# Second experts of a two-layer network: gate and up biases moved into the weights

**Profile.** The page is one execution under the profiler, slowest core; times in us unless marked ns, Lnnn a source line. Parts: engine busy times, 40 slices in busy tenths (PEclk is TensorE's granted clock), DMA queues, the critical chain, the costliest instruction groups (busy, mean ns, idle before and its releaser), DMA issues. The chain is left out here.

```text
span 1421.7 us, 26802 instructions
## 1 busy us (share of the span) xinstructions
PE 1231.5 (87%) x9363; PEld 704.4 (50%) x9363; DVE 1069.3 (75%) x2785; ACT 787.3 (55%) x1106; POOL 353.5 (25%) x343
## 2 busy tenths in 40 slices
PE   7999999999999999999997881277699599889993
PEld 4533444444444444444434551166256377778873
DVE  5588999999999999999972988533267555567565
ACT  5337878877878878777885550011155343244441
POOL 5410000000000000000001431675223325767552
PEclk9759999999999999999997995555799799899997
DMA  5714512212212211210110115383720001222244
GB/s 197 262 62 157 174 58 87 87 58 87 88 37 81 88 73 72 102 42 32 58 58 1 45 60 180 59 182 93 266 89 1 1 2 35 58 69 86 66 128 131
DMA packets 75021, 124.75 MB, mean 88 GB/s; under 512 B 11684, under 2 KB 46354, under 8 KB 74827
## 3 DMA queue, kind: packets, MB, share of 16 engines
q1 hardware_dynamic: 67787, 110.02, 22.7%
q0 software_dynamic: 7104, 13.02, 4.0%
HBM read 61.16 MB, written 66.29 MB: 90 GB/s over the span
## 5 line engine op out<-in xcount | busy, mean ns | idle before, releaser
L802 DVE TENSOR_REDUCE mx<-psum 128x1 f32<-128x512 f32 x1024 | 624.1, 680 | 37.9 <-PE psum L659 37.9
L758 ACT ACTIVATE probs<-psum 128x1024 f32<-128x1024 f32 x512 | 519.9, 1026 | 144.2 <-PE psum L676 144.2
L659 PE MATMUL psum<-akT,aqT 32*128 32x512 f32 x1024 | 387.5, 517 | 9.2 <-DVE mx L802 2.4
L695 PE MATMUL psum<-probs,vaug 128*32 128x256 f32 x4096 | 327.6, 398 | 0.1
L676 PE MATMUL psum<-aqT,akT 32*128 32x512 f32 x1024 | 260.7, 501 | 0.1
L659 PEld LDWEIGHTS psum<-akT,aqT 32*128 32x128 f32 x1024 | 179.0, 189 | 63.4 <-DVE mx L802 49.6
L676 PEld LDWEIGHTS psum<-aqT,akT 32*128 32x128 f32 x1024 | 97.2, 185 | 203.2 <-issue 184.7
L695 PEld LDWEIGHTS psum<-probs,vaug 128*32 128x32 f32 x4096 | 85.1, 109 | 124.3 <-ACT probs L758 59.8
L413 POOL TENSOR_TENSOR vaug<-vrows,bv_sb 128x256 f32<-128x256 f32 x16 | 11.5, 726 | 511.4 <-PE psum L695 511.4
L2089 POOL DMA_INDIRECT pair_rows<-yo,dest x78 | 77.6, 995 | 54.3 <-DVE dest L2588 40.7
L2080 POOL DMA_INDIRECT slot_rows<-slotrows,slot x64 | 62.2, 971 | 30.6 <-issue 15.4
(11 more groups left out here) (304 smaller groups left out, 1820.3 us busy)
## 6 DMA issues: line engine op xcount, KB each, us to landing
slot_rows<-pads SPq DMA_DIRECT2D x32, 585.0 KB
pick_rows<-zeros SPq DMA_DIRECT2D x48, 256.0 KB
yk<-pick_rows SPq DMA_DIRECT2D x8, 1536.0 KB, 6.8
aqT<-query_operands SPq DMA_DIRECT2D x16, 512.0 KB, 3.7
akT<-key_operands SPq DMA_DIRECT2D x16, 512.0 KB, 4.6
xg<-slot_rows SPq DMA_DIRECT2D x78, 65.0 KB
query_operands<-qhi SPq DMA_DIRECT2D x8, 512.0 KB
key_operands<-khi SPq DMA_DIRECT2D x8, 512.0 KB
```

The costliest lines, as they stand in the source:

```text
L659: last = e.matmul(bank[:], qT[g][r, i * P:(i + 1) * P], kT[g][r, c * 512:(c + 1) * 512], start=True, stop=True)
L695: last = e.matmul(ctxp[h * R:(h + 1) * R, q], vaug[g][:, kt, h, :], probs[:, (2 * k + h // 2) % SLOTS, h % 2, q], start=(kt == 0 and part ...
L758: a.activation(probs[:, n % SLOTS, :, :], scores[:, n % 2, :, :], ACT.Exp)\
L802: dve.reduce_max(mx[:, h, i, c:c + 1], bank[:], X_AXIS).then_inc(tp_free, 1)
```

**Timings so far.**

- time, median of 3 runs: 1424.55 us (1422.68 to 1428.94)
- profiled execution: its time / its span: 1423.5 us / 1421.7 us
- TensorE busy: 1231.5 us, 87%
- VectorE busy: 1069.3 us, 75%
- ScalarE busy: 787.3 us, 55%
- GpSimd busy: 353.5 us, 25%
- mean granted TensorE clock: 0.902 of full speed

**Computes.**

```python
x = x + _L1_ffn_ref(_layernorm(x, axis=-1), ...)

def _L1_ffn_ref(x, router_w, gate_w, gate_b, up_w, up_b, down_w, down_b):
    ...                                   # probs: softmax, the two largest, renormalised
    g = jnp.einsum('nd,edf->nef', xf, gate_w) + gate_b      # d = 128, e = 8, f = 256
    u = jnp.einsum('nd,edf->nef', xf, up_w) + up_b
    h = jax.nn.silu(g) * u
    expert_out = jnp.einsum('nef,efd->ned', h, down_w) + down_b
    y = jnp.einsum('ne,ned->nd', probs, expert_out)
```

**Change tried.** The bias product of gate and up leaves the tile loop. Instead the input gets + 1 as it is split into parts, and every expert's gate and up weights get a shift row added, the same for all 128 rows: (bias - column sum) / 128. The shift is computed in `pick_slots` for all eight experts: a product that spreads the biases (seven of them before the weights are awaited, into banks 1 to 7, the eighth when bank 1 has been copied), and one with a matrix of -1/128 on top, then a copy by ScalarE. The addition of the shift and the split into high and low parts are done expert by expert in the eight rounds of the first experts, by VectorE, ScalarE and VectorE; GpSimd splits nothing any more. The gate and up weights are loaded ahead of those of the first experts, the down weights behind them. The down bias keeps its product.

```diff
--- before.py
+++ after.py
@@ -1229,17 +1229,21 @@
         both2 = sb("bothk2", [E0, 2 * CAP])
         found = sb("found", [E0, CAP])
         keys, slotv = t["keys"], t["slotv"]
+        mean = sb("mean7", [P, P])
         own, turned = sem("p5_dve_steps"), sem("p5_turned")
+        mean_set, shift_done, shift_copied = (sem("p5_" + n) for n in ("mean_set", "shift_done", "shift_copied"))
+        w7 = t["w7"]
+        w7["gub"], w7["pick"] = sb("gub7", [E1, 2 * F1]), sb("pick7", [E1, E1, P])
         block = ctx.enter_context(nc.Block())
 
         @block.sync
         def _(sp):
 
+            t["w7"]["load"](sp)
             for g in range(WB5):
                 t["w5"]["load_up"](sp, g)
                 t["w5"]["load_down"](sp, g)
-
-            t["w7"]["load"](sp)
+            t["w7"]["load_down"](sp)
             for w in ("w8", "w9", "w10"):
                 load_weights(sp, t[w])
             for s in t["spent3"]:
@@ -1247,7 +1251,14 @@
 
         @block.gpsimd
         def _(pool):
-            t["w7"]["do_split"](pool)
+            pool.memset(mean[:], -1.0 / D).then_inc(mean_set, 1)
+
+        @block.scalar
+        def _(a):
+            for e in range(E1):
+                a.wait_ge(shift_done, e + 1)
+                a.activation(w7["shift"][:, e, :], ps[1 + e % 7][:], ACT.Copy).then_inc(shift_copied, 1)
+            a.wait_ge(shift_copied, E1)
 
         @block.vector
         def _(dve):
@@ -1276,6 +1287,21 @@
 
         @block.tensor
         def _(e):
+            e.wait_ge(mean_set, 1)
+            def bias_product(x):
+                e.matmul(ps[1 + x % 7][:], w7["pick"][:, x, :], w7["gub"][:], start=True, stop=False)
+
+            e.wait_ge(w7["biases_loaded"], 32)
+            for x in range(7):
+                bias_product(x)
+            e.wait_ge(w7["loaded"], 32)
+            for x in range(E1):
+                if x == 7:
+                    e.wait_ge(shift_copied, 1)
+                    bias_product(x)
+                e.matmul(ps[1 + x % 7][:], mean[:], w7["raw"][:, x, :, :].rearrange("p w f -> p (w f)"),
+                         start=False, stop=True).then_inc(shift_done, 1)
+            e.wait_ge(w7["down_loaded"], 16)
             e.wait_ge(own, t["pick_steps"] - 5)
             e.transpose(ps[0][0:CAP, 0:E0], found[:], t["ident"][0:E0, 0:E0]).then_inc(turned, 1)
 
@@ -1445,6 +1471,7 @@
                 a.activation(silu[:, g % 2, :], ps[2 + g % 2][0:I0, :], ACT.Silu).then_inc(sil, 1)
                 if g + 1 < NGR:
                     turned_rows(g + 1)
+                t["w7"]["high_part"](a, g)
 
         @block.vector
         def _(dve):
@@ -1486,7 +1513,12 @@
                     results(g - 1)
                 if g + 1 < NGR:
                     addresses(g + 1)
+                t["w7"]["add_shift"](dve, g)
+                if g:
+                    t["w7"]["low_part"](dve, g - 1)
             results(NGR - 1)
+            t["w7"]["low_part"](dve, NGR - 1)
+            dve.wait_ge(t["w7"]["split"], E1)
 
 
 H1, DH1 = 4, 32
@@ -1501,29 +1533,37 @@
     for n in ("high", "low"):
         w[n] = sb("gateup7" + n, [P, E1 * 2 * F1], F32R)
     w["down"] = sb("down7", [P, E1 * NF * D])
-    w["loaded"], w["split_high"], w["split"] = (sem("w7_" + n) for n in ("loaded", "high_parts", "low_parts"))
+    w["loaded"], w["biases_loaded"], w["down_loaded"], w["shifted"], w["split_high"], w["split"] = (
+        sem("w7_" + n) for n in ("loaded", "biases_loaded", "down_loaded", "shift_added", "high_parts", "low_parts"))
 
     def load(sp):
+        sp.dma_start(w["gub"][:], t["gub1"]).then_inc(w["biases_loaded"], 16)
+        sp.dma_start(w["pick"][:], t["pick8"]).then_inc(w["biases_loaded"], 16)
         for i, n in enumerate(("gate_w1", "up_w1")):
             sp.dma_start(w["raw"][:, :, i, :], t[n].rearrange("e d f -> d e f")).then_inc(w["loaded"], 16)
+
+    def load_down(sp):
         sp.dma_start(w["down"][:].rearrange("p (m d) -> p m d", d=D),
-                     t["down_w1"].rearrange("e (n p) d -> p (e n) d", p=P)).then_inc(w["loaded"], 16)
-
-    def split(pool):
-
-        pool.wait_ge(w["loaded"], 48)
-        raw = w["raw"][:].rearrange("p e w f -> p (e w f)")
-        HALF = E1 * F1
-        for i in range(2):
-            h = slice(i * HALF, (i + 1) * HALF)
-            pool.tensor_copy(w["high"][:, h], raw[:, h]).then_inc(w["split_high"], 1)
-        pool.wait_ge(w["split_high"], 2)
-        for i in range(2):
-            h = slice(i * HALF, (i + 1) * HALF)
-            pool.tensor_tensor(w["low"][:, h], raw[:, h], w["high"][:, h].bitcast(F32), ALU.subtract)\
-                .then_inc(w["split"], 1)
-        pool.wait_ge(w["split"], 2)
-    w["load"], w["do_split"] = load, split
+                     t["down_w1"].rearrange("e (n p) d -> p (e n) d", p=P)).then_inc(w["down_loaded"], 16)
+
+    def of_expert(buf, e):
+        return buf[:, e * 2 * F1:(e + 1) * 2 * F1]
+
+    def raw_of(e):
+        return w["raw"][:, e, :, :].rearrange("p w f -> p (w f)")
+
+    def add_shift(dve, e):
+        dve.tensor_tensor(raw_of(e), raw_of(e), w["shift"][:, e, :], ALU.add).then_inc(w["shifted"], 1)
+
+    def high_part(a, e):
+        a.wait_ge(w["shifted"], e + 1)
+        a.activation(of_expert(w["high"], e), raw_of(e), ACT.Copy).then_inc(w["split_high"], 1)
+
+    def low_part(dve, e):
+        dve.wait_ge(w["split_high"], e + 1)
+        dve.tensor_tensor(of_expert(w["low"], e), raw_of(e), of_expert(w["high"], e).bitcast(F32), ALU.subtract)\
+            .then_inc(w["split"], 1)
+    w["load"], w["load_down"], w["add_shift"], w["high_part"], w["low_part"] = load, load_down, add_shift, high_part, low_part
     return w
 
 
@@ -1918,7 +1958,7 @@
     return w
 
 
-BROW = 2 * F1 + D
+BROW = D
 
 
 def feed_and_experts(nc, t, sem, ps):
@@ -2278,8 +2318,7 @@
 
                     e.wait_ge(kown, (FIRST_LATE - 1) * KEY_STEPS + 1)
                 stand_alone(e)
-                e.matmul(bank, one2[:], brow[:, bass.ds(expert[n] * BROW, W)], start=True, stop=False)
-                e.matmul(bank, xh[:, n % 2, :], w_high[:, at], start=False, stop=False)
+                e.matmul(bank, xh[:, n % 2, :], w_high[:, at], start=True, stop=False)
                 e.matmul(bank, xl[:, n % 2, :], w_high[:, at], start=False, stop=False)
                 e.matmul(bank, xh[:, n % 2, :], w_low[:, at], start=False, stop=True).then_inc(up, 1)
 
@@ -2303,14 +2342,14 @@
                     e.wait_ge(xs, NC)
                 stand_alone(e)
                 bank = ps[6 + n % 2][:, 0:D]
-                e.matmul(bank, one2[:], brow[:, bass.ds(expert[n] * BROW + W, D)], start=True, stop=False)
+                e.matmul(bank, one2[:], brow[:, bass.ds(expert[n] * BROW, D)], start=True, stop=False)
                 for i in range(2):
                     last = e.matmul(bank, hidT[:, n % 2, i * P:(i + 1) * P],
                                     w_down[:, bass.ds(expert[n] * F1 + i * D, D)], start=False, stop=(i == 1))
                 last.then_inc(dn, 1)
 
             e.wait_ge(brow_in, 32)
-            e.wait_ge(t["w7"]["split"], 2)
+            e.wait_ge(t["w7"]["split"], E1)
             for n in range(2):
                 turn_tile(n)
             expert_of(0)
@@ -2394,7 +2433,7 @@
                 a.wait_ge(xturned, n + 1)
                 if n >= 2:
                     a.wait_ge(up, n - 1)
-                a.activation(xh[:, n % 2, :], ps[0][:, 0:P], ACT.Copy).then_inc(xhs, 1)
+                a.activation(xh[:, n % 2, :], ps[0][:, 0:P], ACT.Copy, bias=1.0).then_inc(xhs, 1)
 
             def silu(n):
                 a.wait_ge(up, n + 1)
@@ -2580,8 +2619,8 @@
                 dve.wait_ge(xhs, n + 1)
                 if n >= 2:
                     dve.wait_ge(up, n - 1)
-                dve.tensor_tensor(xl[:, n % 2, :], ps[0][:, 0:P], f32(xh[:, n % 2, :]), ALU.subtract)\
-                    .then_inc(xls, 1)
+                dve.scalar_tensor_tensor(out=xl[:, n % 2, :], in0=ps[0][:, 0:P], scalar=1.0, in1=f32(xh[:, n % 2, :]),
+                                         op0=ALU.add, op1=ALU.subtract).then_inc(xls, 1)
 
                 dve.wait_ge(xld[n % XB], 16 * (n // XB + 1))
                 d, (l, j) = n % (2 * YB), divmod(n, TPS)
@@ -2723,6 +2762,7 @@
         picked_rows(t, lambda n, shape: sb(n, shape, F32, c_rows), sem)
         with ExitStack() as c:
             t["w7"]["raw"] = sb("gateup7", [P, E1, 2, F1], F32, c)
+            t["w7"]["shift"] = t["XO"][:].rearrange("p (e k) d -> p e (k d)", e=E1)
             for n, dt in (("slotv", F32), ("tok", F32), ("full", F32), ("gidx", I32)):
                 t[n] = sb(n, [P, E0 // 2], dt, c)
             t["w5"] = pick_weights(t, lambda n, shape: sb(n, shape, F32, c), sem)
@@ -2748,6 +2788,7 @@
         "kconst": krows.astype(np.float32),
         "hmask": (part[:, None] // DH0 == np.arange(H0)[None]).astype(np.float32),
         "block32": (part[:, None] // DH1 == part[None] // DH1).astype(np.float32),
```

(4 more changed lines are left out.)

**Outcome.** Faster: a run takes 1.0% less time than it did.

| | before | after |
|---|---|---|
| median, first comparison | 1423.62 us (1421.81 to 1428.94, 4 runs) | 1409.01 us (1406.30 to 1412.60, 4 runs) |
| ratio, 95% interval | | 0.9895 (0.9867 to 0.9924) |
| median, second comparison | 1426.32 us (11 runs) | 1413.51 us (1410.81 to 1422.09, 6 runs) |
| ratio, 95% interval | | 0.9906 (0.9873 to 0.9939) |
| profiled execution, span | 1421.7 us | 1410.8 us |

The change gains about 1%, 13 to 15 us. An execution's time depends on how long TensorE is granted half clock (1.2 GHz) in the attention stages, which the change does not touch: one kernel of this study took 1416.85 us at a mean granted clock of 0.904 and 1436.63 us at 0.881. In its profile, the one of 1436.63 us, TensorE ran at half clock from 54.4 to 173.9 us, 119.5 us, where the kernel before had 58.0 us and the kernel after 47.8 us.

A forecast was written before the change was run, and what follows sets the result against it. TensorE was taken to bound the second experts' tile loop, with GpSimd's scatters limiting early tiles and VectorE the last. Gains of 5 to 6, 9 and 3 to 4 us, together about 18 us, gave 1406 us (1398 to 1414).

The forecast's parts named there:

- Step 1: Tile loop of the second experts, 78 tiles: TensorE sets the pace, one tile taking it 1.88 us.
- Step 2: Tile loop: without the bias product 0.31 us per tile goes, 24 us if all 78 tiles give it back.
- Step 3: First 32 tiles: VectorE begins to wait for one of eight result buffers near tile 28; 5 to 6 us gained, not 10.
- the ring's argument: First 24 tiles: GpSimd's scatters and router sends take 2.55 us per tile, slower than TensorE, so the eight result buffers fill.
- The discount: First 32 tiles: gain counted as 5 to 6 us instead of 10, because VectorE would wait for a result buffer.
- Step 4: Last 16 tiles: additions of pairs fill VectorE too, so 3 to 4 us of 5 are gained.
- Step 5: Slot search and first experts' eight rounds: added shift products, copies and operations lie off the path.
- The rival: Result ring and VectorE hold the second experts; new operations lengthen the first experts' rounds by 16 us: 1436 us; slower 0.02.

**Why the prediction was right in direction and range, and wrong in its terms.**

**The cause.** The kernel is faster because 78 gate and up bias products left TensorE's stream, which gives about 8 us of the tile loop, and because the bias rows that GpSimd clears at the start of the last stage are a fifth as wide, which gives 2.4 to 3.7 us by the profiles (by the times 6 to 8 us, with intervals that allow 3 and less). A kernel before with only these two things done, its gate and up biases left out, took 1412.25 us where the kernel after took 1413.51 and the one before 1426.32. The prediction said 1406 us (1398 to 1414), from a gain of 18 us in the loop alone; 1409.01 us was measured. The direction was reasoned rightly. That the number came out within 3 us was luck: the loop gave 7.9 us and not 18, and what brought the whole to 14.6 us was a gain at the start of the stage that the prediction did not see, with some 2.5 us that no stage accounts for.

**Step 1, TensorE sets the pace of the loop: right.** In both kernels ScalarE waits for it in tiles 26 to 62, and VectorE for ScalarE behind it. With only the product taken out of the kernel before, the loop took 153.8 us against 161.4, and 153.5 in the kernel after.

**Step 2, each tile gives back 0.31 us, the time from the start of the bias product to the next start: wrong, and the main error.** The middle of the loop went from 1.92 to 1.78 us per tile: 0.14 us. Two things make the difference.
- 0.085 us of the 0.316 belong to the place, not to the product. Whichever product stands first behind the transpose takes that long to the next: the product of the high parts took 230 ns as the second, 315 ns as the first. So only a step of 0.23 us left. The other steps suggest that the 0.085 us are the transpose's own time: with the index loaded only once, a transpose in front of another took 108 ns to the next start and one in front of a product 28 ns, and the product behind it 85 ns more than the next. No run tried this.
- About 0.08 us came back as a wait for TensorE's own sequencer. In every tile it loads the next expert's index (a record of 301 ns, then 151 ns of register work), and from the start of that load to the first hidden transpose's weight load 0.72 us pass in the median of both kernels. With one product more in front, more of this was covered. With the index loaded only once, the middle of the loop ran at 1.815 us per tile with the bias product and at 1.60 us without it: the removal is then worth 0.216 us, close to the whole step of 0.23. With the loads in place it is 0.14. The sequencer cost 0.11 us per tile before and 0.18 after. The wait that tells of it was in the profile before, 8.0 us "issue" ahead of the hidden transposes in 36 tiles (11.0 us after), but it is not the cost: 8.0 us are 0.22 us per tile, and half of the 0.11 us stood one step on, behind the second hidden transpose (82 ns to the next start, 27 without the load). Loading the index only once also spares the address arithmetic, so the index load's share alone stays open; both figures rest on one execution each.

**Step 3, the ring of eight result buffers will hold VectorE near tile 28, so the first 32 tiles give 5 to 6 us: the ring was not seen to hold, and they gave 2.5 us.** The next 30 gave 4.3 us where 9 were forecast. The pace behind the ring's argument was misread by one: the result sent at 1307.15 us is the 24th, so GpSimd needed 61.2 / 23 = 2.66 us per tile and not 2.55. It did fall behind, but at most six results had not begun their scatter at a time, in either kernel. Between 1262 and 1375 us no wait of VectorE in the kernel after is for a scatter; one of 1.1 us appears with the index loaded once, where the tiles come at 1.60 us. The first 26 tiles, among which the router chunks stand, gave 1.7 us (61.97 to 60.24), where 26 x 0.14 would be 3.6. TensorE's waits for VectorE's hidden rows grew from 3.7 to 5.1 us there, up to 2.5 us at a time, and its mean granted clock was 0.92 and not 0.94: 10.2 us at half clock, 6.8 before. How much each took is not shown. The discount was right to make, its reason was not.

**Step 4, the last 16 tiles give 3 to 4 us: 1.1 us.** VectorE's additions of pairs (2.2 us every four tiles) leave TensorE waiting there: its waits for VectorE's hidden rows grew from 1.2 to 2.4 us, and 30.26 us became 29.17.

**Step 5, what is added lies off the path: right.** From the transpose of the found slots to the end of the last result of the first experts, the four profiles with the new rounds took 83.0 to 85.2 us and the four without 83.6 to 86.2. The kernel without shifted weights, shift products and new load order took 1412.25 us against 1413.51 us for the kernel after: 1.3 us less, with intervals of over 8 us that overlap, so the times leave room for a small cost and the stretches show none. The rival, that the new operations all lengthen the eight rounds by 16 us together, is thereby out.

**What was left out: the width of the rows.** The diff's one line `BROW = D` shortens GpSimd's clearing from 4.44 to 1.03 us, and VectorE's four normalisations beside it from 5.05 to 1.64 us. With the wide clearing put back into the kernel after they took 5.06 us again, and the kernel 1417.90 us. GpSimd was not on the path; the engine beside it was. The Trainium skill, "SBUF — State Buffer", section "Who interferes with whom", says that a `tensor_scalar` of VectorE can enter a two-port mode and then contends with GpSimd for a shared port pair, and that whichever issues first holds it for its whole instruction. The traces agree: GpSimd began 0.03 us ahead, and VectorE's first two operations ended only after the clearing.

**What stays open.** Loop, start of the stage and the last 0.5 us add up to 11 to 12 us, and the two comparisons give 14.6 and 12.8 us; the spread that the granted clock in the attention stages brings could hide the rest, but does not explain it. The gap stands with the narrow rows: with the product alone taken out the kernel took 1417.36 us, 7.0 less than before, near the 7.6 us that its loop gave, while the narrow rows brought 6 to 8 us by the times and 2.4 to 3.7 by the profiles. Three of the four profiles with wide rows also took 2 us longer in the stage ahead of the clearing (139.5 to 140.0 us from the last result of the first experts to the first normalisation, against 136.8 to 137.9 in the others), with one more stretch of 6.8 us at half clock; nothing here shows that the rows have to do with it.

**What to carry to other kernels.**

An instruction's start-to-start step is not what its removal gives: look at which part of it belongs to its place in the stream (compare the same kind of instruction in first and in second place), and at waits marked "issue" on the same engine, which here grew as the work in front of them shrank. Register loads and address arithmetic in an engine's own stream are work of that engine; count them beside the matrix products. And when a diff makes a buffer smaller, look at what is cleared or copied with it and which engine runs beside that.

**What the runs showed of the hardware that was not expected.**

- A register load from on-chip memory on TensorE's sequencer took 301 ns, and 0.72 us passed from its start to the weight load that stands behind it in the program (medians); it began while the first of three products of 0.23 to 0.32 us each was running, and they did not cover all of it. Leaving it and the address arithmetic out was worth 0.18 us per tile, more than leaving out one product of 128x128x512 (0.14 us).
- The product (128x128 weights, 512 columns) that follows a 128x128 transpose took 0.315 us to the next start, the ones behind it 0.23 us with operands of the same shapes, and the transpose itself 0.028 us.
- A clearing of 128x5120 on GpSimd (4.44 us) held a 128x128 `tensor_scalar` of VectorE, 0.33 us when undisturbed, for 4.48 us.
